# The delta rule's first token from copies, and a rebuilt border between two layers

## The edit

Token 0 starts from a zero state. Before, a seed with ones in its place was multiplied, summed and added as for every token; now `first_miss` writes the miss from copies of key and value and takes one from the diagonal, and TensorE's first update starts the bank itself. GpSimd scales group 0's values before its queries and signals them apart. In group 1, the third projection is cut in two parts around token 0's first update; its scaling on GpSimd now stands at tokens 2 and 3, the second half ahead of token 2's output products. One more expert tile (`STATES_AT`) precedes TensorE's wait for the sorted states. At the border the banks of the output projection are ordered anew, three normalisations stand between the residual additions, the filter arguments lie in another place, and the spreading of the entry filter goes from GpSimd to ScalarE, inside the loop over groups.

```diff
@@ -32,6 +32,7 @@
 FIRST = 3
+X1_BANKS = [4, 5, 6, 7, 0, 2, 1, 3]
 GATED_AT = 6
@@ -45,7 +46,7 @@
 IN_ROWS = N // ET
-STATES_AT = 15
+STATES_AT = 16
 CG, CH = 4, 8
@@ -187,7 +188,6 @@
         by_k = [q.rearrange("p (k n f) -> p k n f", k=HD, n=2) for q in q_prod]
-        seed = copies[1]
         last_copy = copies[(T - 1) % 2]
@@ -213,7 +213,7 @@
         znT, x1_acc, v_acc = tDE[:, 0:N], tDE[:, N:2 * N], tK
-        arg_h, arg_f = tC[:, 0:T * NP1], tC[:, 512:512 + NH * T]
+        arg_h, arg_f = tC[:, 0:T * NP1], tF[:, N - NH * T:N]
         toep = tC[:, 1024:1024 + NG * T]
@@ -521,11 +521,8 @@
-                if t == 0:
-                    dve.wait_ge(s("seed_ready"), 1)
-                else:
-                    dve.wait_ge(s(f"state{hf}"), t)
-                v.tensor_tensor(half(k_prod, hf), half(state if t else seed, hf), over_j(k_tm[:, t * P + hf * 64:t * P + (hf + 1) * 64]),
+                dve.wait_ge(s(f"state{hf}"), t)
+                v.tensor_tensor(half(k_prod, hf), half(state, hf), over_j(k_tm[:, t * P + hf * 64:t * P + (hf + 1) * 64]),
                                 ALU.mult).then_inc(s(f"k_product{hf}"), 1)
@@ -536,6 +533,18 @@
+            def first_miss(hf):
+
+                k = k_tm[:, hf * 64:(hf + 1) * 64].rearrange("p (h k) -> p h k", k=HD)
+                v.tensor_copy(pred_of(hf)[:, :, 0:HD], k).then_inc(s(f"k_product{hf}"), 1)
+                dve.wait_ge(s(f"k_product{hf}"), 1)
+                v.tensor_scalar(pred_of(hf)[:, :, HD:J], value_of(0, hf), -1.0, None, ALU.mult).then_inc(s(f"missing{hf}"), 1)
+                dve.wait_ge(s(f"missing{hf}"), 1)
+                link(v.tensor_tensor(half(outer, hf), over_j(kb_tm[:, hf * 64:(hf + 1) * 64]),
+                                     pred_of(hf).unsqueeze(3).broadcast_to([P, H // 2, J, HD]), ALU.mult))
+                own = outer[:, hf * HALF:(hf + 1) * HALF].rearrange("p (h n) -> p h n", n=J * HD)[:, :, 0:64:9]
+                v.tensor_scalar(own, own, 1.0, None, ALU.subtract).then_inc(s(f"outer{hf}"), 1)
+
             def spread_miss(t, hf):
@@ -543,11 +552,14 @@
-            for t in range(T):
+            dve.wait_ge(s("first_scaled"), 1)
+            first_miss(LO)
+            first_miss(HI)
+            for t in range(1, T):
                 if t % ST == 0:
...
                 by_key(t, LO)
-                if t >= 1:
+                if t >= 2:
                     spread_miss(t - 1, HI)
@@ -555,9 +567,9 @@
                 predict(t, HI)
-                if t % ST == 0 and t // ST + 1 < NS:
+                if t == 1 or (t >= ST and t % ST == 0 and t // ST + 1 < NS):
                     norm_sums(t // ST + 1)
-                elif t % ST == 1 and t // ST + 1 < NS:
+                elif t == 2 or (t >= ST and t % ST == 1 and t // ST + 1 < NS):
                     norm_scales(t // ST + 1)
@@ -665,22 +677,25 @@
                 dve.wait_ge(s("x_biased"), n + 1)
-                v.tensor_tensor(xi, ps[(4 + n) % 8][:], xi, ALU.add).then_inc(s("x1_ready"), 1)
+                v.tensor_tensor(xi, ps[X1_BANKS[n]][:], xi, ALU.add).then_inc(s("x1_ready"), 1)
                 dve.wait_ge(s("x1_ready"), n + 1)
...
                     mean_var(first_tiles)
-                elif n == 5:
+                elif n == 4:
                     dve.wait_ge(s("std_ready"), 4)
...
                     second_var(first_tiles)
+                    normalise(TURN_ORDER[0], tA, tG).then_inc(s("xn_ready"), 1)
+                elif n == 5:
+                    dve.wait_ge(s("std_ready"), 5)
+                    second_std(first_tiles)
+                    normalise(TURN_ORDER[1], tA, tG).then_inc(s("xn_ready"), 1)
+                elif n == 6:
+                    normalise(TURN_ORDER[2], tA, tG).then_inc(s("xn_ready"), 1)
             link(last)
             mean_var(middle_tiles)
-            dve.wait_ge(s("std_ready"), 5)
-            second_std(first_tiles)
-            for m in range(FIRST):
-                normalise(TURN_ORDER[m], tA, tG).then_inc(s("xn_ready"), 1)
             dve.wait_ge(s("std_ready"), 6)
@@ -764,6 +779,7 @@
             dve.wait_ge(s("filters_ready"), 1)
+            dve.wait_ge(s("enter_ready"), 2)
             for m in range(4):
@@ -955,9 +971,10 @@
                     copy_state(t - 1, HI)
-                if r == 0 and g - 1 < NS:
-                    if g - 1 >= 2:
-                        take_qkv(g - 1, 2)
+                if t == 1:
+                    norm_roots(1)
+                if r == 0 and g - 1 >= 2 and g - 1 < NS:
+                    take_qkv(g - 1, 2)
                     norm_roots(g - 1)
@@ -1027,17 +1044,19 @@
                     square_o(j - STATES_AT - 3)
+            square_o(4)
             roots(0)
-            square_o(5)
             bias_out(NT - 1)
             gate_out(NT - 2)
+            square_o(5)
             gate_out(NT - 1)
...
             act.wait_ge(s("args_ready"), 1)
-            a.activation(tC[:, 0:1024], tC[:, 0:1024], ACT.Exp).then_inc(s("exps_ready"), 1)
+            a.activation(arg_h, arg_h, ACT.Exp)
+            a.activation(arg_f, arg_f, ACT.Exp).then_inc(s("exps_ready"), 1)
             link(a.activation(carry, M["polesF"], ACT.Exp, scale=float(T)))
@@ -1058,8 +1077,16 @@
+            def spread_enter(n):
+                if n == 0:
+                    act.wait_ge(s("enter_ready"), 1)
+                    act.wait_ge(s("o_meaned"), NS)
+                last = a.activation(enter[:].rearrange("p (g a t) -> p g a t", g=NH, a=CH)[:, :, n, :],
+                                    arg_f.rearrange("p (g t) -> p g t", g=NH), ACT.Copy, scale=M["mask8"][:, n:n + 1])
+                if n == CH - 1:
+                    last.then_inc(s("enter_ready"), 1)
+
             spread_taps(0)
-            root(some_tiles(rstd, False), some_tiles(var, False), eps5, (s("var_ready"), 6), s("std_ready"))
             act.wait_ge(s("wo0_done"), NS)
@@ -1074,8 +1101,6 @@
             for n in range(NS + 2):
-                if n == 2:
-                    root(some_tiles(rstd2, False), some_tiles(var, False), eps6, (s("var_ready"), 7), s("std_ready"))
                 if 1 <= n <= NS:
@@ -1084,16 +1109,21 @@
                     start_taps(1, n - 2, x1_acc, [ps[2], ps[3]])
+                if n == 2:
+                    root(some_tiles(rstd, False), some_tiles(var, False), eps5, (s("var_ready"), 6), s("std_ready"))
                 if n < NS:
...
                     act.wait_ge(s("xn_turned"), NS + n + 1)
-                    if n == 2:
-                        act.wait_ge(s("enter_ready"), 1)
-                    elif n == FIRST:
+                    if n == FIRST:
                         act.wait_ge(s("filters_ready"), 1)
                     a.activation(tC[:, i * SC:(i + 1) * SC], ps[4][:], ACT.Copy).then_inc(s("xnT_ready"), 1)
+                if n == 2:
+                    root(some_tiles(rstd2, False), some_tiles(var, False), eps6, (s("var_ready"), 7), s("std_ready"))
                 if n < CG - 1:
                     spread_taps(n + 1)
+                elif n < CG - 1 + 4:
+                    spread_enter(2 * (n - CG + 1))
+                    spread_enter(2 * (n - CG + 1) + 1)
                 if n >= GATED_AT:
@@ -1262,11 +1292,10 @@
             turn_xn(7)
-            for n in range(3):
-                project0(1, n, taps4)
-            for n in range(3):
-                turn0(1, n)
+            project0(1, 0, taps4)
+            project0(1, 1, taps4)
             pe.wait_ge(s("xnT_ready"), NS)
+            project0(1, 2, (0, 1))
             onehot = gates[:, 2 * T * E0:3 * T * E0]
@@ -1284,10 +1313,8 @@
                     c = hf * HALF + n * SC
-                    if t == 0:
-                        t_.matmul(state[:, c:c + SC], lhsT=ident, rhs=seed[:, c:c + SC], start=True, stop=True)
                     last = t_.matmul(state[:, c:c + SC], lhsT=F["nident"], rhs=outer[:, c:c + SC],
-                                     start=False, stop=True, skip_group_check=True)
+                                     start=t == 0, stop=True, skip_group_check=True)
                 last.then_inc(s(f"state{hf}"), 1)
@@ -1336,8 +1363,16 @@
-            for t in range(T):
-                if t >= 1:
+            update(0, LO)
+            project0(1, 2, (2, 3))
+            turn0(1, 0)
+            turn0(1, 1)
+            update(0, HI)
+            turn0(1, 2)
+            beside(0, 0)
+            beside(0, 1)
+            for t in range(1, T):
+                if t >= 2:
                     update(t - 1, HI)
@@ -1471,7 +1506,7 @@
                 for t in range(i * ST, (i + 1) * ST):
-                    o = ps[(4 + n) % 8][:, (t % ST) * P:(t % ST + 1) * P]
+                    o = ps[X1_BANKS[n]][:, (t % ST) * P:(t % ST + 1) * P]
                     last = t_.matmul(o, lhsT=tG[:, t * P:(t + 1) * P], rhs=F["woT"], start=True, stop=True)
@@ -1505,7 +1540,8 @@
                         pe.wait_ge(late_in, 16)
-                        pe.wait_ge(s("x1_ready"), NS)
```

(26 more changed lines are left out.)

## The computation

```python
def delta_rule(q, k, v, beta):                    # 16 heads of 8, S is 8 x 8 per head, from zero
    for each token:
        pred = k_t S
        S = S + beta_t * k_t (v_t - pred)
        o_t = q_t S
# layer 0: x = x + rmsnorm(delta_rule(conv(xn Wq), conv(xn Wk), silu(conv(xn Wv)), sigmoid(xn Wbeta))) Wo + bo
#                + expert_ffn(xn)                 # each token to the best of 8 experts, xn = layernorm(x)
# layer 1: xn = layernorm(x); z = rmsnorm(xn)
#          x2, x1, v = split(short_conv(z Win))
#          h[t] = sum_n residues[n] * exp(log_poles[n] * t)
#          y = (fftconv(x1 * v, h) + D_skip * x1 * v) * x2; y = y Wout + xn
#          x = x + (y + gated_mlp(rmsnorm(y))) + two_of_eight_lora_ffn(xn)
```

## The kernel as it stood

| | us |
|---|---|
| median of 3 runs | 807.05 (805.12 to 807.17) |
| the profiled execution | 810.51 |
| its span | 808.7 |
| first key product of VectorE starts | 44.22 |
| TensorE begins its products on the sorted states | 396.30 |
| first residual addition at the border starts | 495.74 |
| GpSimd's spreading of the entry filter (L1863, 8 operations) | 499.46, for 8.02 |
| first added tap (L693) starts | 525.11 |

### One profiled run, no edit

The page is one execution under the profiler, slowest core; times in us unless marked ns, Lnnn a source line. Parts: engine busy times, 40 slices in busy tenths (PEclk is TensorE's granted clock), DMA queues, the critical chain, the costliest instruction groups (busy, mean ns, idle before and its releaser), DMA issues.

```text
span 808.7 us, 9620 instructions
## 1 busy us (share of the span) xinstructions
PE 722.4 (89%) x3328; PEld 473.2 (59%) x3328; DVE 515.6 (64%) x819; ACT 381.6 (47%) x665; POOL 413.6 (51%) x362
## 2 busy tenths in 40 slices
PE   2999999999999777899699987486999999998997
PEld 1645555545555334788599845354885556555665
DVE  7478999999999999099433547997775100011342
ACT  1553644545455423578355325366546464554321
POOL 1027699888999999455222229333036433555000
PEclk9999999999999999999799657598899999999999
DMA  8000002004001005953610041000000000000011
GB/s 334 1 0 1 1 1 105 0 1 173 15 17 65 20 14 135 229 177 112 202 69 2 1 161 28 0 1 1 1 1 2 0 1 1 0 1 1 27 39 40
DMA packets 25679, 40.00 MB, mean 49 GB/s; under 512 B 10840, under 2 KB 18904, under 8 KB 25184
## 3 DMA queue, kind: packets, MB, share of 16 engines
q1 hardware_dynamic: 23136, 35.16, 13.7%
q0 software_dynamic: 2496, 4.24, 1.6%
HBM read 31.45 MB, written 11.91 MB: 54 GB/s over the span
## 4 chain that ended last, share of the span: by engine, by line
PE 59%; DVE 26%; issue 5%; DMA 4%; POOL 3%; ACT 2%; SPq 1%; DVEq 0%; POOLq 0%
PE state L1289 7%; PE ps L1220 6%; PE ps L1421 4%; DVE ps L535 4%; DVE tK L542 4%; PE state L1636 3%; PE state L1623 3%; PE state L1629 3%; PE ps L1645 3%; DVE tK L528 3%; PE state L1685 3%; PE ps L1676 3%; PE ps L1305 2%; DVE pred L595 2%; PE state L1380 2%
## 5 line engine op out<-in xcount | busy, mean ns | idle before, releaser
L1806 POOL TENSOR_TENSOR tI<-tJ,tDE 128x512 f32<-128x512 f32 x124 | 156.3, 1295 | 37.0 <-ACT tJ L936 36.6
L1289 PE MATMUL state<-tK,fx 128*128 128x512 f32 x256 | 127.7, 621 | 18.1 <-DVE tK L542 17.3
L936 ACT ACTIVATE tJ<-state 128x1024 f32<-128x1024 f32 x64 | 65.3, 1022 | 103.2 <-DVE tK L528 99.8
L1220 PE MATMUL ps<-tC,wt 128*128 128x512 f32 x192 | 93.0, 603 | 1.5 <-DVE tC L428 0.9
L1289 PEld LDWEIGHTS state<-tK,fx 128*128 128x128 f32 x256 | 45.6, 192 | 79.9 <-DVE tK L542 41.1
L535 DVE TENSOR_REDUCE ps<-tK 128x128 f32<-128x1024 f32 x64 | 78.3, 1224 | 1.1
L528 DVE TENSOR_TENSOR tK<-state,tFG 128x1024 f32<-128x1024 f32 x62 | 75.2, 1213 | 5.7 <-PE state L1289 4.9
L542 DVE TENSOR_TENSOR tK<-tFG,ps 128x1024 f32<-128x1024 f32 x64 | 77.7, 1214 | 1.1
L1305 PEld LDWEIGHTS ps<-fx,tI 128*128 128x128 f32 x512 | 57.3, 141 | 22.0 <-issue 21.7
L1897 POOL TENSOR_TENSOR tK<-tJ 128x512 f32<-128x512 f32 x28 | 34.6, 1266 | 62.0 <-PE ps L1645 54.4
L1305 PE MATMUL ps<-fx,tI 128*128 128x128 f32 x512 | 61.3, 273 | 3.8 <-ACT tFG L941 2.0
(11 more groups left out here) (277 smaller groups left out, 1470.4 us busy)
## 6 DMA issues: line engine op xcount, KB each, us to landing
tBH<-experts SPq DMA_DIRECT2D x12, 514.5 KB, 5.3
tDE<-experts SPq DMA_DIRECT2D x11, 514.5 KB, 3.7
xs<-blank SPq DMA_DIRECT2D x1, 2990.0 KB, 16.0
tBH<-xs SPq DMA_DIRECT2D x1, 2080.0 KB, 9.5
tA<-x SPq DMA_DIRECT2D x4, 512.0 KB, 6.7
tA<-x SPq DMA_DIRECT2D x1, 2048.0 KB, 7.8
tJ<-maps SPq DMA_DIRECT2D x2, 1024.0 KB, 11.1
tBH<-y SPq DMA_DIRECT2D x1, 2048.0 KB, 7.9
```

Of the source, the lines that this page charges most:

```text
L936: a.activation(copies[t % 2][:, hf * HALF:(hf + 1) * HALF], state[:, hf * HALF:(hf + 1) * HALF], ACT.Copy).then_inc(s(f"state_copied{hf}"), 1)
L1220: last = t_.matmul(ps[5 + n if g < 2 else 5][:], lhsT=fold0[:, tap * 3 * P + n * P:tap * 3 * P + (n + 1) * P], rhs=tC[:, g * SC + tap * P: ...
L1289: last = t_.matmul(state[:, c:c + SC], lhsT=F["nident"], rhs=outer[:, c:c + SC], start=False, stop=True, skip_group_check=True)
L1806: last = g.tensor_tensor(out, half(copies[t % 2], hf)[:, :, n * HD:(n + 1) * HD, :], q.unsqueeze(2).broadcast_to([P, H // 2, HD, HD]), ALU ...
```

## A guess before measuring

The prediction took three successive stretches on the chain of waits to bound the kernel: first tokens 3.2, states 3 and border 5 us. Their sum of 11.2 us takes 807.05 to about 796 us, between 790 and 802.

## Measured

Change in run time: -1.6%.

The kernel after took 793.34 us (792.38 to 793.92) beside 806.49 us of the kernel before: ratio 0.9838, 95% interval 0.982 to 0.9856, so 13.1 us faster. Its profiled execution took 793.52 us, with a span of 791.7 us.

The account below looks back on a forecast made before the run.

Parts of the forecast that it names:

- The states: TensorE's 6.2 us wait for the sorted states: one more expert tile, about 4 us, moves in; 3 us net, an estimate.
- the low clock: Stage behind the wait: TensorE's lower clock, if it starts one block of state products earlier, takes back 3.2 us.
- The first tokens: Token loop's start, TensorE nearly full until token 24: late logits from 67.4 to near 64.2 us, 3.2 us earlier.
- The border: Small statistics and normalisations before the tap loop, which VectorE bounds: about 5 us arrive in that loop.
- the overlap: Border: five VectorE statistics take 0.96 us each beside GpSimd's entry-filter spreading, 0.17 without; they cost 4 us.
- the new order: Border: first three normalisations (4.6 us) move between residual additions; TensorE turns them meanwhile, VectorE's own work stays the same.
- ScalarE's eight extra copies: Tap loop: ScalarE has room for them; in the way to the other side they delay the loop by 6 us.
- My sum: Whole kernel: first tokens 3.2, states 3 and border 5 give 11.2 us, so 807.05 becomes about 796 us.
- The way to the other side: Low clock two blocks earlier, over the output projection, 6.5 us; tap loop 6 us late: 808 to 810 us; slower 0.03.

## Looking back

### Why the prediction held: 796 us said, 793.3 measured

**The main cause**, the largest of three parts, is the expert tile that moved ahead of TensorE's wait for the sorted states. The whole change without that move took 799.06 us; with it, the kernel took 793.34 us. By the ratios to the kernel before, the move is worth 4.8 us on top of the rest, and 8.3 us (0.9897, 0.9839 to 0.9956) when it alone is put into the kernel before, because it then also removes an overlap at the border that the rest removes in any case. Stage by stage, over several traces each, the traces show about 3.3 us from the first tokens, 5.3 us from the stage of the states and 4.1 us from that overlap, 12.7 of the 13.1 us.

**The states: right mechanism, size too small.** I said that the tile fills 4 us of a 6.2 us wait, that the low clock sets in one block earlier and takes back 3.2 us, and that a shorter wait returns some: 3 us net. The wait fell to 2.0 us. From the first product on the sorted states to the second roots, three traces with the tile behind the wait took 81.76, 81.51 and 81.23 us, and three with the tile moved took 75.94, 75.48 and 77.27 us: 5.3 us less on average. Between the trace of the same change without the tile's move (81.23 us) and that of the full change (75.94 us), the terms are:

| term | us gained |
|---|---|
| the tile itself (1.73 + 0.22 + 1.73 + 0.22) | 3.90 |
| eight transposes behind the wait, 1.97 to 1.09 | 0.88 |
| TensorE idle behind the transposes, 0 to 0.90 | -0.90 |
| the next tile's first products, 3.70 to 1.96 | 1.74 |
| the last tile's second products, 3.49 to 1.92 | 1.57 |
| the last two state blocks, 3.79 + 6.67 to 5.96 + 6.97 | -2.47 |
| the first state block, 3.50 to 3.74 | -0.24 |
| the other pieces of tiles, some of them slow in only one of the traces | 0.8 |

That is 5.3 us. The faster transposes gave nothing, as the idle time behind them took it back. The term that was mis-sized is what comes back. The low clock cost 2.5 us at the end and not 3.2, and the rest returned 4.1 us where I allowed 2.2: the products right behind the shorter wait, the last tile, which now ends before the clock falls, and slow pieces in between. Not all of it is certain to return. In the changed kernel with the entry filter's spreading back on GpSimd, the wait was 1.6 us, the next tile's first products still took 3.60 us, and the stage 77.27 us.

A kernel that kept the tile where it was and gave TensorE seven useless products in place of the wait had its transposes at 0.89 us and the next products at 1.96 us; its stage took 77.63 us. That says, in one trace, that the low clock right behind the 6.2 us wait came from the wait. The time of that kernel, 2.1 us less than the kernel before, does not exclude zero, so how much of the clock reaches the time is not shown.

**The two traces over-read this stage.** In the profiled execution of before it took 85.33 us, 3.8 us more than the average of three other traces with the same code there: one more state block ran at 6.67 us.

```profile
469.22 6.67 PE ps L1421 x32
```

That is nearly all of the 4 us between the difference of the spans (17.0) and of the medians (13.1).

**The first tokens: the size right.** I said 3.2 us, by following TensorE's order to the late logits. Over four traces each, VectorE takes them at 67.42, 69.17, 69.50 and 67.98 us with the old start and at 65.05, 65.14, 64.96 and 64.03 us with the new one, 3.7 us earlier on average. TensorE begins on the sorted states at 396.30, 395.94 and 398.21 us in three traces with the old start and at 394.02, 393.37, 393.57 and 393.23 us in four with the new one, so 3.3 us come through the whole token loop. The first token's part alone made the kernel 3.1 us faster (ratio 0.9961, 0.993 to 0.9992). Which of its pieces does it (the seed products left out, the third projection cut in two, or the scaling moved) was not tried.

**The border: the overlap as said, the new order not.** I gave 5 us: 4 from five statistics that no longer wait beside GpSimd's spreading of the entry filter, and so 1 for normalisations placed between the additions. The border's part alone gave 3.7 us (ratio 0.9954, 0.9925 to 0.9982). The first residual addition and the first added tap are 29.37, 29.30 and 29.18 us apart in the three traces where the spreading runs beside the statistics, and 25.19 us where the same code runs but the spreading happens to end first: 4.1 us are the overlap, as predicted. With the normalisations in the new places and no overlap they are 26.11, 26.11, 26.10 and 25.48 us apart. So the new order gives nothing up to the first tap, and is 0.3 to 0.9 us longer: VectorE now waits 2.1 to 2.8 us for ScalarE's root of the other groups' statistics, which stands inside the loop over groups; before, normalisations filled that time. Up to the products of the leaving filter the new order comes out 0.8 us ahead (66.90 us on average of those four, beside 67.67), less than the 1.7 us by which these four differ. ScalarE's eight extra copies cost no 6 us: the one trace of the four without them has the shortest times (25.48 and 66.03 us), by 0.6 and 0.4 us at least, so the copies may cost about 1 us.

**What the prediction missed.** It did not see that two parts of the change remove the same overlap. Alone, the moved tile already brings GpSimd's spreading ahead of the statistics, and the move to ScalarE takes it off GpSimd altogether. With the spreading put back on GpSimd in the changed kernel, it took 793.85 us, and the spreading was over at 490.84 us, before the statistics at 491.45 us. The three parts alone sum to 15.1 us and together give 13.1, a difference that the intervals of the parts would not show without the traces. My sum counted the 4 us once and so was not hurt by it. It came out 1.9 us short because the states gave 2.3 us more than I took, while the 1 us for the new order did not come. The way to the other side, a low clock that spreads over the output projection and ScalarE late by 6 us, did not come.

### What to carry to other kernels

Work that is needed later anyway, put ahead of a wait of TensorE, can pay twice where the wait is long enough to lower the clock: once for the work (3.9 us here) and once for the products behind the wait (1.7 us, in three of the four traces with a short wait or none; in the fourth they stayed slow). A faster piece gives nothing where an idle time follows it, so add up the whole stage: the transposes' 0.88 us went into 0.90 us of standing still. When two engines slow each other, ask what order of time they are in after the other parts of the change; a part may already have separated them, and the gains of the parts then do not add. Before a stage is read from a pair of traces, compare it with another trace that has the same code in that stage: 3.8 us of a 9.4 us difference here belonged to one execution.

### What was not expected of the hardware

In the kernel before, VectorE's statistics of 128x16 on SBUF took 0.95 to 0.97 us in a row beside GpSimd's multiplications of 128x512 (8.02 us for eight, so 1.00 each), and 0.17 to 0.19 us where GpSimd was not working. It is as if each waited for one whole GpSimd operation; a single one of 1.02 us also stands beside a single GpSimd multiplication of 1.04 us, in the kernel before with the tile alone moved. The additions that read PSUM and the batch statistics were not slowed. An addition inside the spreading took 0.67 us, and elsewhere they take 0.67 to 0.69 us:

```profile
499.46 8.02 POOL L1863 TENSOR_TENSOR tJ<-tC 128x512 f32<-128x512 f32 x8
500.40 0.67 DVE L668 TENSOR_TENSOR tA<-ps,tA 128x512 f32<-128x512 f32 x1
```

The Trainium skill ("SBUF — State Buffer", section "SBUF: two separate sides") says that GpSimd and VectorE share one pair of ports, which is locked for a whole instruction, and that of VectorE's operations those with two SBUF inputs or in a two-port mode need it. The trace agrees where it can: three of the five slowed statistics have two SBUF inputs, the additions have one of theirs in PSUM, and the batch statistics have one input. The other two slowed statistics have a single SBUF input (L373, L377); whether they ran in a two-port mode, no trace shows.

A TensorE that worked through the wait was granted 1.00 of its clock from 380 to 440 us, and the one that waited 6.2 us in the kernel before was granted 0.87, 0.88 and 0.91 in the three stretches of 20 us there. At the other end of the stage, from 460 to 480 us, the granted clock is 0.50 to 0.54 in all eight traces, at or near the 1.2 GHz level, while TensorE is busy for 14.5 to 20.0 of the 20 us. By then the expert tiles had ended, and state products, head means and spreads were left; where the tile had not moved, the last tile's second products already ran slow (3.49 us in place of 1.92). A busy row full of nines does not tell the speed; the row of the clock beneath it does.
